# First chunk of a deformable convolution by column tiles, corner weights on VectorE, and another split of copies and stores at the end

## What was changed

Chunk 0 is worked off by column tile: 27 steps of a third of the size, nine of each tile, instead of nine steps. Its hats and magnitudes are made by tile. Its first two offset tiles are matmuls ahead of the small `gram` products and the third behind them. The search for the far offsets of chunk 0 moves from ahead of the first step to behind step 8. The other work is placed by tables of step numbers. The corner weights of the far samples move from GpSimd to VectorE. The third chunk's magnitudes and hats move on ScalarE from ahead of the first chunk's sample copy (magnitudes) and behind its two convolution copies (hats) to between these. At the end the last transposed slots are copied half by VectorE and half by ScalarE, the transposition of the last but one group moves up between the halves of the last matmuls, and three of nine stores are issued from ScalarE's queue.

```diff
+SUBS = TAPS * HT
+STEPS = SUBS + TAPS * (HT - 1)
+OFFSETS_BEHIND = {4: (1, 0), 10: (1, 1), 16: (1, 2), 26: (2, 0), 29: (2, 1), 31: (2, 2)}
+TAKEN_BEHIND = {5: (0, 2), 10: (1, 0), 17: (1, 1), 25: (1, 2), 28: (2, 0), 32: (2, 1), 35: (2, 2)}
+FOUND_BEHIND = {8: 0, 26: 1, 35: 2}
+WEIGHED_BEHIND = {14: 0, 33: 1, 40: 2}
+CONV_BEHIND = {33: 0, 39: 1}
+SCALAR_STORES = (2, 6, 10)
...
 # TensorE
             for k in range(KC):
                 pe.wait_ge(ld_first[k], 32)
-                for wt in range(HT):
-                    last = nc.tensor.matmul(bank(wt), xc[:, 0, k, wt, :], woff[:, k, :], start=(k == 0), stop=(k == KC - 1))
+                for wt in range(2):
+                    last = nc.tensor.matmul(bank(7 - wt), xc[:, 0, k, wt, :], woff[:, k, :], start=(k == 0), stop=(k == KC - 1))
...
+            for n in range(STEPS):
+                ck, wt = step(n)[0:2]
+                pe.wait_ge(prod_v_done, n + 1)
+                if n < SUBS:
...
+                    transposed_sum(lambda c, w, q: products(n)[:, c, q], first=(n % TAPS == 0), only=wt).then_inc(prod_v_used, 1)
+                else:
...
+                if n in OFFSETS_BEHIND:
+                    at, w = OFFSETS_BEHIND[n]
+                    pe.wait_ge(off_taken, HT * at + w if at > 1 or w else 1)
+                    offsets(at, w, off_ps)
+                if n in CONV_BEHIND:
+                    convolve(CONV_BEHIND[n])
+                if n >= SUBS - 1 and (n + 1) % TAPS == 0:
+                    far_sum_of(ck)
...
 # VectorE
-            find_largest(0)
...
+            for n in range(STEPS):
+                ck, wt, i, j = step(n)
...
+                if n < SUBS:
+                    weight = tap_w[:, wt]
+                    then(nc.vector.tensor_tensor(weight, haty[:, 0, i, wt], hatx[:, 0, j, wt], ALU.mult))
+                    if used_before(n) > 0:
+                        ve.wait_ge(prod_v_used, used_before(n))
+                    rows = weight.rearrange("p (r q) -> p r q", q=PATCH).unsqueeze(1).broadcast_to([128, C, PATCH, PATCH])
+                    nc.vector.tensor_tensor(products(n).rearrange("p c (r q) -> p c r q", q=PATCH), window(ck, i, j)[:, :, wt], rows, ALU.mult).then_inc(prod_v_done, 1)
...
+                if n in TAKEN_BEHIND:
+                    at, w = TAKEN_BEHIND[n]
+                    take_offsets(at, w, off_ps if at else bank(4))
+                if n in FOUND_BEHIND:
+                    find_largest(FOUND_BEHIND[n])
+                if n in WEIGHED_BEHIND:
+                    weigh_corners(WEIGHED_BEHIND[n])
...
+            def weigh_corners(ck):
+                ve.wait_ge(pixels_found, ck + 1)
+                corner_weights(nc.vector.tensor_tensor, nc.vector.tensor_scalar, then, far_gen[:, ck % 2], far_off[:, ck % 2].rearrange("p k a -> p a k"))
...
 # ScalarE
-            for ck in range(2):
-                magnitudes(ck)
-                all_hats(ck)
-            magnitudes(2)
+            for wt in range(1, HT):
+                magnitudes_of(wt)
+                hats_of(wt)
+            magnitudes(1)
+            all_hats(1)
             for ck in range(HT):
...
+                if ck == 0:
+                    magnitudes(2)
+                    all_hats(2)
                 for oc in range(2):
                     ac.wait_ge(conv_done, 2 * ck + oc + 1)
                     nc.scalar.activation(convs[:, oc, ck, :], last_conv[0], ACT.Copy).then_inc(conv_taken, 1)
                 if ck == 0:
-                    all_hats(2)
...
+                if p - 4 in SCALAR_STORES:
+                    lo, hi = p - 4, p - 2
+                    ac.wait_ge(out_done, hi)
+                    ac.wait_ge(out_added, hi)
+                    nc.scalar.dma_start(out[2 * lo:2 * hi, 0:TOK - 1].rearrange("b t d -> t b d"), h[0:TOK - 1, 2 * lo:2 * hi, :]).then_inc(stored, 16)
...
 # GpSimd, find_pixels
+                nc.gpsimd.nop().then_inc(pixels_found, 1)
...
-                corner_weights(then, g, d)
```

More of the change, by code:

```diff
@@ L255, in fusion_program @@
         y2_ps = [bank(0 if q == MG - 1 else 6)[:, 0:D] for q in range(MG)]
-        yT_ps = [bank(1 if q == MG - 1 else 7)[0:DC, 0:256].rearrange("p (j n) -> p j n", j=2) for q in range(MG)]
+        yT_ps = [[bank(7)[0:DC, 128 * j:128 * j + 128] if q < MG - 1 else bank(1 + 6 * j)[0:DC, 0:128] for j in range(2)] for q in range(MG)]
         pair_ps = [bank(n)[:, 0:D] for n in (2, 3, 4, 5)]
@@ L303, in fusion_program, with step, hat_count, products @@
         rsum2_done, out_scaled, out_added = sem("rsum2_done"), sem("out_scaled"), sem("out_added")
-        def hat_count(ck, i, j):
-            return ck * 2 * WIN + max(HAT_AT["y", i], HAT_AT["x", j])
+        def step(n):
+            if n < SUBS:
+                return (0, n // TAPS) + ORDER[n % TAPS]
+            return (1 + (n - SUBS) // TAPS, None) + ORDER[(n - SUBS) % TAPS]
+        def hat_count(ck, wt, i, j):
+            before = 2 * WIN * (wt if ck == 0 else HT - 1 + ck)
+            return before + max(HAT_AT["y", i], HAT_AT["x", j])
+        def products(n):
+            if n < SUBS:
+                return prod_v[:, n % (PRODS * HT) // HT, :, n % HT]
+            return prod_v[:, (n - SUBS) % PRODS]
+        def used_before(n):
+            if n < SUBS:
+                return n - PRODS * HT + 1
+            m = n - SUBS
+            return SUBS - HT * (PRODS - 1 - m) if m < PRODS else n - PRODS + 1
         def window(ck, i, j):
@@ L347, in turns_ahead, with corner_weights, by_corner @@
             return max(0, min(NG, ceil(g + PE_TURN[name] - PE_TURN[other] - 1e-6)))
+        def corner_weights(tt, ts, run, g, d):
+            n = g.shape[2]
+            pos, low = g[:, 0:2], g[:, 2:4]
+            hat, near = (g[:, at:at + 4].rearrange("p (e a) n -> p e a n", e=2) for at in (8, 12))
+            outside, weight = (g[:, at:at + 4].rearrange("p (e f) n -> p e f n", e=2) for at in (4, 0))
+            run(tt(hat[:, 1], pos, low, ALU.subtract))
+            run(ts(hat[:, 0], hat[:, 1], -1.0, 1.0, ALU.mult, ALU.add))
+            run(tt(near[:, 0], d, hat[:, 1], ALU.subtract))
+            run(ts(near[:, 1], near[:, 0], 1.0, None, ALU.add))
+            run(tt(g[:, 12:16], g[:, 12:16], g[:, 12:16], ALU.mult))
+            run(ts(g[:, 12:16], g[:, 12:16], (RAD + 0.5) ** 2, None, ALU.is_lt))
+            def by_corner(v, axis):
+                one = v[:, :, axis]
+                return one.unsqueeze(2 - axis).broadcast_to([128, 2, 2, n]) if axis else one.unsqueeze(2).broadcast_to([128, 2, 2, n])
+            run(tt(outside, by_corner(near, 0), by_corner(near, 1), ALU.mult))
+            run(ts(outside, outside, -1.0, 1.0, ALU.mult, ALU.add))
+            run(tt(weight, by_corner(hat, 0), by_corner(hat, 1), ALU.mult))
+            run(tt(weight, weight, outside, ALU.mult))
         block = ctx.enter_context(nc.Block())
@@ L463, in _ @@
             for lo, hi in zip(STORE_CUT[:-1], STORE_CUT[1:]):
+                if lo in SCALAR_STORES:
+                    continue
                 sp.wait_ge(out_done, hi)
@@ L482, in offsets, with transposed_sum @@
                 last.then_inc(off_done, 1)
-            def transposed_sum(piece, ck=0, first=False, final=False, each=None):
+            def transposed_sum(piece, ck=0, first=False, final=False, each=None, only=None):
                 for n in range(KC * HT):
+                    if only is not None and n % HT != only:
+                        continue
                     k, wt = n // HT, n % HT
@@ L495, in transposed_sum @@
                     last = nc.tensor.matmul(acc[:, 128 * n:128 * n + 128], piece(c, wt, slice(128 * half, 128 * half + 128)), ident, is_transpose=True,
-                                            start=(first and n % 4 == 0), stop=True, skip_group_check=True)
+                                            start=(first and (n % 4 == 0 if only is None else n in BANK_FIRST[only])), stop=True, skip_group_check=True)
                     if final and n + 1 in SAMP_CUT and n + 1 < KC * HT:
@@ L532, in _ @@
                 for c in range(2):
-                    nc.tensor.matmul(bank(3 + i)[0:DC, 0:D + 1], wqT[:, c, DC * i:DC * i + DC], wkT[:, c, :], start=(c == 0), stop=(c == 1))
+                    nc.tensor.matmul(bank(i)[0:DC, 0:D + 1], wqT[:, c, DC * i:DC * i + DC], wkT[:, c, :], start=(c == 0), stop=(c == 1))
             for j in range(2):
                 for c in range(2):
-                    last = nc.tensor.matmul(bank(5)[0:DC + j, j:j + 1], wkT[:, c, DC * j:DC * j + DC + j], bq[:, c:c + 1], start=(c == 0), stop=(c == 1))
+                    last = nc.tensor.matmul(bank(2)[0:DC + j, j:j + 1], wkT[:, c, DC * j:DC * j + DC + j], bq[:, c:c + 1], start=(c == 0), stop=(c == 1))
@@ L537, in _ @@
             last.then_inc(gram_done, 1)
+            for k in range(KC):
+                last = nc.tensor.matmul(bank(4), xc[:, 0, k, 2, :], woff[:, k, :], start=(k == 0), stop=(k == KC - 1))
+            last.then_inc(off_done, 1)
             pe.wait_ge(gram_taken, 1)
```

(111 more changed lines are left out.)

18 lines of the change are left out of this document (9 added, 9 removed).

## The program it belongs to

```python
off = conv(x, offset_w, stride=16) + offset_b         # a (dy, dx) for each of 256 taps of each patch
py, px = base_y + ki + dy, base_x + kj + dx
y0, x0 = floor(py), floor(px); wy1, wx1 = py - y0, px - x0
sampled = (gather(y0, x0)*wy0*wx0 + gather(y0, x0+1)*wy0*wx1
           + gather(y0+1, x0)*wy1*wx0 + gather(y0+1, x0+1)*wy1*wx1)
y = einsum("bhwkc,ock->bohw", sampled, Wk)
h = concat([gelu(batch_norm(y)), txt], axis=1)
h = h + attention(layernorm(h))
h = h + soft_moe(layernorm(h))                        # 64 slots, 192 -> 768 -> 192
```

## Baseline

| | us |
|---|---|
| median of 3 runs (lowest to highest) | 450.24 (449.35 to 452.02) |
| the profiled execution, its own time | 449.87 |
| its span | 447.2 |
| busy: TensorE / VectorE / ScalarE / GpSimd | 407.3 / 233.5 / 161.4 / 152.9 |

### One profiled run, no edit

How to read it: one execution, slowest core, us unless ns; L and a number is a source line. 1 busy time by engine, 2 the same in 40 slices (tenths; PEclk the granted TensorE clock), 3 DMA queues, 4 the chain that set the end, 5 groups by cost and what they waited for, 6 DMA issues and landing times.

```text
span 447.2 us, 9490 instructions
## 1 busy us (share of the span) xinstructions
PE 407.3 (91%) x3664; PEld 295.5 (66%) x3664; DVE 233.5 (52%) x480; ACT 161.4 (36%) x481; POOL 152.9 (34%) x319
## 2 busy tenths in 40 slices
PE   6999799699779999999999999989999999778794
PEld 2456556667758679999999999845554545334473
DVE  0167999599998366787777657202121211101244
ACT  1084600307201263576767667811212111111143
POOL 0027776677776033654545344200000000000024
PEclk9999999899999999999999999999999999988998
DMA  8992005753002349970502051799999999999987
GB/s 264 368 310 73 3 2 184 237 183 109 2 2 90 106 137 419 425 292 3 213 1 107 21 193 51 254 427 423 418 422 421 420 421 422 421 420 420 416 330 216
DMA packets 28560, 107.87 MB, mean 241 GB/s; under 512 B 4705, under 2 KB 16227, under 8 KB 19299
## 3 DMA queue, kind: packets, MB, share of 16 engines
q1 hardware_dynamic: 26787, 107.10, 61.5%
q0 software_dynamic: 1728, 0.16, 0.7%
HBM read 95.40 MB, written 11.85 MB: 240 GB/s over the span
## 4 chain that ended last, share of the span: by engine, by line
PE 63%; DVE 17%; DMA 12%; issue 4%; ACT 2%; SPq 1%; POOL 0%; POOLq 0%; DVEq 0%
DVE arena L860 10%; DMA arena<-weights 9%; PE psum L722 6%; PE psum L747 6%; PE psum L600 6%; PE psum L610 5%; PE psum L701 5%; DVE psum L852 4%; PE psum L526 4%; PE psum L495 4%; PE psum L518 4%; PE psum L481 4%; PE psum L621 3%; PE psum L630 2%; PE psum L649 2%
## 5 line engine op out<-in xcount | busy, mean ns | idle before, releaser
L495 PE MATMUL psum<-arena 128*128 128x128 f32 x540 | 63.7, 278 | 13.5 <-DVE arena L860 9.9
L495 PEld LDWEIGHTS psum<-arena 128*128 128x128 f32 x540 | 61.0, 149 | 18.5 <-DVE arena L860 11.8
L860 DVE TENSOR_TENSOR arena<-arena,psum 128x2304 f32<-128x2304 f32 x26 | 66.4, 2554 | 7.1 <-PE psum L495 6.3
L1424 POOL TENSOR_TENSOR arena<-arena 113x192 f32<-113x192 f32 x15 | 8.5, 589 | 150.5 <-ACT arena L1211 150.5
L1009 DVE COPY arena<-psum 128x192 f32<-128x192 f32 x16 | 5.7, 358 | 96.9 <-PE psum L747 96.9
L1199 ACT ACTIVATE arena<-psum 128x768 f32<-128x768 f32 x16 | 13.0, 812 | 112.1 <-PE psum L722 108.2
L722 PE MATMUL psum<-arena 128*32 128x384 f32 x512 | 49.5, 505 | 0.0
L701 PE MATMUL psum<-arena 128*32 128x384 f32 (+1 forms) x384 | 36.8, 454 | 10.0 <-issue 8.9
L747 PE MATMUL psum<-arena 128*32 128x192 f32 x768 | 36.1, 326 | 1.9 <-DMA arena<-weights 1.9
L722 PEld LDWEIGHTS psum<-arena 128*32 128x32 f32 x512 | 18.0, 114 | 25.6 <-issue 25.6
L747 PEld LDWEIGHTS psum<-arena 128*32 128x32 f32 x768 | 26.7, 110 | 8.9 <-issue 2.9
(11 more groups left out here) (161 smaller groups left out, 747.3 us busy)
## 6 DMA issues: line engine op xcount, KB each, us to landing
arena<-weights SPq DMA_DIRECT2D x63, 1152.0 KB, 20.0
far_d<-arena SPq DMA_DIRECT2D x3, 1152.0 KB, 8.5
arena<-far_d SPq DMA_DIRECT2D x3, 1152.0 KB, 5.1
arena<-x_halo SPq DMA_DIRECT2D x2, 1296.0 KB, 11.4
out<-arena SPq DMA_DIRECT2D x7, 336.0 KB
arena<-x_cols SPq DMA_DIRECT2D x2, 1152.0 KB, 7.4
off_d<-arena SPq DMA_DIRECT2D x3, 768.0 KB, 4.3
h_d<-arena SPq DMA_DIRECT2D x2, 1152.0 KB, 4.2
```

Of the source, the lines that this page charges most:

```text
L495: last = nc.tensor.matmul(acc[:, 128 * n:128 * n + 128], piece(c, wt, slice(128 * half, 128 * half + 128)), ident, is_transpose=True, star ...
L860: nc.vector.tensor_tensor(pixels(prod_v[:, n % PRODS]), window(ck, i, j), bcast_c(tap_w), ALU.mult).then_inc(prod_v_done, 1)
```

## Forecast, written ahead of the run

VectorE was taken to bound the front until about 146 us; gains of 7.1, 5.2 and 2.5 against costs of 8, 6, 3, 2 and 7 gave +11 us, less about 0.5 and a little for overlap: 459 us, range 448 to 466.

## Timing with the edit

Run time went up by 3.8%.

The changed kernel takes 467.34 us (median of 4 runs, 466.15 to 470.54) against 450.08 us before: 1.0378 times as long, 95% interval 1.0327 to 1.0428. That is slower, as forecast, by 17.3 us in place of 9, and 1.3 us above the range. The profiled execution took 466.86 us; its span is 464.8 us (before 447.2).

A forecast was written before the change was run, and what follows sets the result against it.

The forecast's parts named there:

- VectorE bounds the front, and whatever lengthens its chain delays the rest one for one: Until about 146 us VectorE was taken as the bound, so anything lengthening its chain delays all later stages equally.
- The sum for VectorE's chain, +11 us: Gains of 7.1, 5.2 and 2.5 us against costs of 8, 6, 3, 2 and 7 us: +11 us.
- the earlier start less the search: First step moves from 29.92 to about 19.5 us; less 3.3 us of search that only moves, 7.1 us gained.
- old waits gone: VectorE's 5.23 us wait at 88.58 us and one of about 2.5 us near 40 us disappear.
- column steps: In chunk 0, three column steps of 1.52 us take 4.6 us instead of 3.66; nine times 0.9 costs 8 us.
- weights: Corner weights on VectorE, ten small dependent operations, add some 2 us in each of three chunks: 6 us.
- the first pixels: First corner weights stand behind step 14, near 47 us, but pixels come near 50 us: 3 us of waiting.
- waits for magnitudes: The third search directly follows its last offsets and waits about 2 us for magnitudes.
- The bank wait, 7 us: Chunk 2's magnitudes and hats precede ScalarE's bank-freeing copy; TensorE resumes transposing late, VectorE lacks product buffers: some 7 us lost.
- Some 2 us taken off the sum, as waits may overlap: A little was taken off the forecast total because some of the waits may overlap.
- 0.5 us for the new copies and stores at the end: Two-engine copies and the stores at the kernel's end were to give back about 0.5 us.
- The strongest way to the other side: Column steps nearer 1.3 us, chunk 2's hats hidden behind VectorE's work: 446 us; any faster outcome had chance 0.17.

## Afterwards

### Why the prediction was right in direction and too low

The main cause of the measured outcome is VectorE's chain of steps through the first three chunks, which came out 16.0 us longer, and in it above all a new wait of 9.29 us. VectorE waits for product buffers that TensorE empties, TensorE for a PSUM bank (a buffer of its sums) to finish the first convolution in, and ScalarE copies that bank out only behind the ten operations of the third chunk's hats. The delay reaches TensorE's last sum by two ways that arrive 1.0 us apart. The products end at 162.6 us in place of 146.6. The third chunk's far samples come last: GpSimd stands 8.81 us for corner weights that VectorE now makes behind its wait, and issues its last scatter at 157.38 us in place of 139.30. The last convolution starts 16.8 us later; the time rose by 17.3. With only the copy that frees the bank put between the hats, the changed kernel took 460.7 us, 6.7 less.

Close behind lies a second chain, GpSimd's work on the third chunk, which begins when VectorE's search of that chunk ends: near 118 us in place of 94. In the changed kernel it did not set the end, as GpSimd had to stand for the weights; that an earlier search alone would have brought the samples no earlier there is read from that wait, and no run tried it. With the copy moved and the weights back on GpSimd it did: TensorE stood 2.97 us for far samples, and the time was still 459.7 us. In the kernel before, with the third search alone moved five steps back, the time was 457.0 us, 7 us more. The two runs nearly meet: GpSimd took the third chunk up at 114.11 us in the one and at 114.30 in the other, and the last convolution started at 157.96 and at 157.19, though only the first of them has the column steps. So some 7.6 of the 17.3 us went with the bank wait and the weights, and of the 9.7 that stayed the late search accounts for about 7. The last 2 to 3 us stay open, and the column steps' own price in time was not measured by itself.

What the prediction said, point by point:

- **VectorE bounds the front, and whatever lengthens its chain delays the rest one for one.** For the change as a whole this held: the products end 16.0 us later and the last convolution starts 16.8 us later. It is no rule for parts of the change. Putting the weights back on GpSimd takes 10.5 us of work and waiting off VectorE, but TensorE's backlog from the bank wait took the bound over: the products ended 6.2 us earlier, the convolution started 6.9 us earlier, and the time fell by 3.5. With the bank's copy moved too, the products ended 12 us earlier, and the time fell by 7.6 us in all, because GpSimd's chain took over. Three chains ran close together, and the forecast summed one. It priced the third search's wait for magnitudes, but put at nothing what its place behind five more steps does to GpSimd.
- **The sum for VectorE's chain, +11 us.** This is the step that failed, in its sizes: the chain came out 16.0 us longer. In the trace: the earlier start less the search -5.4 (8.7 less 3.3; forecast -7.1, as the halo load landed at 21.2 us and not at 19.5); old waits gone -8.8 (5.23, 2.5 and 1.04; forecast -7.7); column steps +8.4 (27 at 1.53 us against 9 at 3.66; forecast +8); weights +6.8 (2.39, 2.20 and 2.20; forecast +6); the first pixels +3.7 (forecast +3); waits for magnitudes +2.2 (forecast +2); the bank +9.3 (forecast +7). These add up to 16.2. The kinds of terms were right; the bank wait, 2.3 us too small, and the earlier start, 1.7 us too large, are most of the gap.
- **The bank wait, 7 us.** Right in mechanism, low in size. The second half of the convolution was costed at 4.2 us and took 6.42, at a mean granted clock of 0.64, after TensorE had stood for 4.55 us.
- **Some 2 us taken off the sum, as waits may overlap, and 0.5 us for the new copies and stores at the end.** This step failed too: neither came. VectorE's waits stood one behind the other in its own order, and the last convolution and all behind it took 297.9 us where they had taken 297.1.
- **The strongest way to the other side: column steps near 1.3 us and hats hidden behind VectorE's own work, 446 us.** Column steps cost 1.53 us and the hats were not hidden.

The column step's price follows from the two sizes in the traces: a third of the elements took 0.43 in place of 0.97 us for the weight and 0.95 in place of 2.55 us for the product, and not the 0.32 and 0.85 that are a third, so 3 x (0.43 + 0.95) = 4.14 us against 3.52: each operation has a fixed part that is paid three times. The Trainium skill (VectorE: DVE Perf Modes, The TRN2 errata) says that VectorE's operations with a source in SBUF pay a fixed extra cost per instruction. The trace agrees: both kinds read SBUF, and 4.14 us are more than 3.52.

The range, 448 to 466, missed by 1.3 us: the discount for overlap (some 2 us) and the excess of the second half convolution at the lower clock (6.42 less 4.22 us) are each larger than that.

### What to carry to other kernels

When two or three engines' chains end close together, a saving or a loss on one of them is not worth its own length: follow every chain to the point where they meet. Here that is the wait of TensorE's last sum for products and for far samples. A step that feeds a long serial chain on another engine is priced by when it comes, not by how long it takes: one search of 3.3 us, moved five steps back, cost 7 us. And where an engine frees a buffer for another one, a long run of its own work put ahead of that copy is paid by whoever waits behind the buffer.

### What the runs showed of the hardware that was not expected

A wait of TensorE can cost more than its length. Half a convolution of 12 matmuls took 4.14 to 4.22 us at a granted clock of 1.00 (2.4 GHz). In the changed kernel the first half took 5.83 us at a mean clock of 0.71, after 2.42 us without work, and the second 6.42 us at 0.64, after 4.55 us of waiting. With the copy between the hats, where TensorE stood 2.03 and 1.20 us ahead of them, they took 4.19 and 4.22 us at 1.00. But the wait's length alone does not decide. After 2.96 and 3.08 us of waiting for the last far samples, TensorE's last 18 transposes took 2.32 and 2.34 us at 1.00 in the kernel before with its first or its third search moved later; after 2.97 and 2.96 us they took 3.45 and 3.91 us at 0.64 and 0.56 in the two runs of the changed kernel with copy and weights both put back, the second also with an earlier first search.

GpSimd's far samples are a serial chain of much the same length in most of the runs: from taking up the third chunk to the last convolution 41.7 to 44.3 us passed in the kernel before and in five of the six variants that were run. It took 46.8 us with only the weights back on GpSimd, where TensorE's backlog came last, and 48.6 in the changed kernel, where VectorE's weights did. About half of it is 18 indirect transfers, most about 0.95 us with 0.3 us before the next (18 x 1.25 = 22.5 us).
